# Normalization per tile at the end of the preceding stage; other orders in the heads, the convolution's sums and weight parts, and the gates' bank signal

## The edit

The variance, the power and the normalization of a tile are done tile by tile at the end of the preceding stage, in three places (after the first attention, after the experts of layer 0, after the convolution); the next stage begins with the transposition, in other banks in the experts. The degrees' power moves to GpSimd's work in the experts, and the row of degrees is broadcast through DRAM and no longer by a product. In the heads VectorE's copies of the normalized rows come before the first sums of squares, GpSimd's self loops come later, and the first projections wait for the low part of the rows only at their third pass. In the convolution the product with the adjacency matrix goes tile by tile for its first two blocks, the products to rows of the first three tiles begin with all blocks but the last, GpSimd splits the weights in parts and only after the hidden rows, and ScalarE rounds some weights later. In the experts the banks are signalled free by one early instruction, and the gates are made by one multiplication.

```diff
@@ -38,6 +38,7 @@
 assert GROUPS == 5 and GROUP * EP < 2 ** FIELD and (GROUP - 2) % UNROLL == 0 and GROUPS * GROUP == CHUNKS
 
 PASSES = ((0, 0), (1, 0), (0, 1))
+TILE_PASSES = ((0, 0), (0, 1), (1, 0))
 
 GH, GO = 4, 64
 LEAK = 0.2
@@ -153,6 +154,28 @@
     for t in range(T):
         nc.vector.tensor_scalar(dst[:, t, :], src[:, t, :], w.mv[:, t, 0:1], w.rstd[:, t:t + 1],
                                 ALU.subtract, ALU.mult).then_inc(done, 1)
+
+
+def tile_variance(nc, own, w, src, t, done):
+
+    tile_moments(nc, own, w, src, t)
+    own.settle()
+    nc.vector.bn_aggr(w.mv[:, t, :], w.stats[:, t, :]).then_inc(done, 1)
+
+
+def tile_deviations(nc, own, w, eps, var_ready, done):
+
+    for t in range(T):
+        own.eng.wait_ge(var_ready, t + 1)
+        own.add(nc.gpsimd.tensor_single_scalar(w.rstd[:, t:t + 1], w.mv[:, t, 1:2], eps, ALU.add))
+        own.settle()
+        nc.gpsimd.tensor_tensor(w.rstd[:, t:t + 1], w.rstd[:, t:t + 1], w.minus_half[:, t:t + 1], ALU.pow).then_inc(done, 1)
+
+
+def tile_standardize(nc, own, w, src, dst, t, rstd_ready):
+
+    own.eng.wait_ge(rstd_ready, t + 1)
+    own.add(nc.vector.tensor_scalar(dst[:, t, :], src[:, t, :], w.mv[:, t, 0:1], w.rstd[:, t:t + 1], ALU.subtract, ALU.mult))
...
@@ -305,11 +329,7 @@
             own.settle()
             nc.gpsimd.tensor_tensor(bias, bias, shift, ALU.add)
 
-            deviation(nc, own, g, 1, 1e-5)
-            pool_eng.wait_ge(degrees, 1)
-            nc.gpsimd.tensor_single_scalar(g.deg[:], g.deg[:], 1.0, ALU.add).then_inc(degrees, 1)
-            pool_eng.wait_ge(degrees, 2)
-            nc.gpsimd.tensor_tensor(g.deg[:], g.deg[:], g.minus_half[:], ALU.pow)
+            tile_deviations(nc, own, g, 1e-5, tile_var, tile_rstd)
 
         @block.vector
...
@@ -469,7 +489,12 @@
                 to = g.x1[:, t]
                 own.add(nc.vector.scalar_tensor_tensor(to, agg[:, b].rearrange("p h o -> p (h o)"), 0.0, to, ALU.max, ALU.add))
                 own.settle()
-                tile_moments(nc, own, g, g.x1, t)
+                tile_variance(nc, own, g, g.x1, t, tile_var)
+
+            def standard(t):
+
+                dve.wait_ge(tails_mm, 3)
+                tile_standardize(nc, own, g, g.x1, g.xn, t, tile_rstd)
 
             dve.wait_ge(rows_in, 16)
             for t in (0, 1, 3, 2):
@@ -486,12 +511,15 @@
                     finish(t - 2)
                 if t == 3:
                     negated_scores(t + 1)
+                    standard(t - 3)
             weigh(T - 1)
             finish(T - 2)
+            for t in range(1, T - 1):
+                standard(t)
             finish(T - 1)
-            all_moments(nc, own, g)
+            standard(T - 1)
             dve.wait_ge(edges_mm, T)
-            nc.vector.tensor_reduce(g.deg[:], aux[1][0:R, DEG:DEG + T * T].rearrange("p (t s) -> p s t", t=T), AX.X, ALU.add).then_inc(degrees, 1)
+            nc.vector.tensor_reduce(g.deg[:], aux[1][0:R, DEG:DEG + T * T].rearrange("p (t s) -> p s t", t=T), AX.X, ALU.add)
 
         @block.scalar
...
@@ -885,7 +913,6 @@
                 nc.gpsimd.memset(xT_parts[part][:, :, N:NF].bitcast(F32), 0.0).then_inc(pads, 1)
             pool_eng.wait_ge(pads, 2)
 
-            pool_eng.wait_ge(xn_ready, T)
             for m in range(3):
                 pool_eng.wait_ge(w_hi, m + 1)
                 rest(nc.gpsimd, w[0][m], raw[0][m]).then_inc(w_lo, 1)
@@ -907,17 +934,18 @@
                 split_weights(i * 2 + 2, 0)
                 split_weights(i * 2 + 3, 1)
             if not top2:
-                deviation(nc, own, g, nth + 1, 1e-5)
+                own.add(nc.gpsimd.tensor_single_scalar(g.deg[:], g.deg[:], 1.0, ALU.add))
+                own.settle()
+                own.add(nc.gpsimd.tensor_tensor(g.deg[:], g.deg[:], g.minus_half[:], ALU.pow))
+                tile_deviations(nc, own, g, 1e-5, tile_var, tile_rstd)
 
         @block.vector
         def _(dve):
             own = Own(dve, vec)
-            standardize(nc, own, g, nth, g.x1, g.xn, xn_ready)
             for k in range(KB):
                 dve.wait_ge(xt_hi, k + 1)
...
@@ -936,6 +964,7 @@
             hidden_rest(0, 0)
             for m in range(3):
                 split_weights(1, 1, m, first=True)
+            nc.vector.memset(cand[:], 0.0).then_inc(rt_free, BANKS)
             hidden_rest(0, 1)
 
             dve.wait_ge(gate_in, GATE_IN)
@@ -957,10 +986,8 @@
 
             def make_gates(source):
 
-                for b in range(BANKS):
-                    at = slice(2 * b, min(2 * b + 2, T))
-                    nc.vector.tensor_tensor(gate[:, at], source[:, at], sums[:, at].unsqueeze(2).to_broadcast([R, at.stop - at.start, E]),
-                                            ALU.mult).then_inc(rt_free, 1)
+                own.add(nc.vector.tensor_tensor(gate[:], source[:], over_experts(sums), ALU.mult))
+                own.settle()
 
             if not top2:
                 make_gates(prob)
@@ -1097,8 +1125,8 @@
 
             for k in range(KB):
                 for t in range(T):
-                    pe.wait_ge(xn_ready, t + 1)
-                    mm = nc.tensor.transpose(fm[k][:, t // 4, t % 4 * R:(t % 4 + 1) * R], g.xn[:, t, k * P:(k + 1) * P], g.ident[0:R, 0:R])
+                    to = rt[1 + k][:, t * R:(t + 1) * R] if t < 4 else (rt[0], aux)[k][:, 0:R]
+                    mm = nc.tensor.transpose(to, g.xn[:, t, k * P:(k + 1) * P], g.ident[0:R, 0:R])
                 mm.then_inc(xt_mm, 1)
             if top2:
...
@@ -1116,7 +1144,8 @@
                     if first:
 
                         pe.wait_ge(xt_hi, KB)
-                        pe.wait_ge(xt_lo, f + 1)
+                        if f and top2:
+                            pe.wait_ge(par_ready, 1)
                     if not first:
                         pe.wait_ge(fm_free, e * 4 + (2 * m + f - 1))
...
         @block.sync
         def _(sp):
+            sp.dma_start(dinv_nodes.rearrange("t r -> r t"), g.deg[:], allow_slow_non_contiguous=True).then_inc(dinv_out, 16)
+            sp.wait_ge(dinv_out, 16)
+            sp.dma_start(dinv_row[:, 0:N], spread(dinv_nodes.rearrange("t r -> (t r)"), R)).then_inc(dinv_in, 16)
             with sp.Fori(0, H - 1) as h:
                 for m in (WK, WQ, WV, WO):
...
@@ -1311,6 +1340,9 @@
                     qk_low(0, what, f)
             weights_low(0, WV)
             weights_low(0, WO)
+            for t in range(T):
+                at = slice(t * R, (t + 1) * R)
+                nc.gpsimd.tensor_tensor(g.edges[:, t, at], g.edges[:, t, at], g.ident[0:R, 0:R], ALU.add).then_inc(loops_added, 1)
             with pool_eng.Fori(0, H - 1) as h:
                 next_head(h + 1)
             for t in range(T):
@@ -1320,11 +1352,6 @@
         @block.vector
         def _(dve):
             own = Own(dve, vec)
-            standardize(nc, own, g, nth, g.x1, g.xn, xn_ready)
-            dve.wait_ge(consts, 9)
-            nc.vector.tensor_tensor(dinv_diag[:, 0:N].rearrange("p (t j) -> p t j", t=T),
-                                    g.ident[0:R, 0:R].unsqueeze(1).to_broadcast([R, T, R]),
-                                    g.deg[:].unsqueeze(2).to_broadcast([R, T, R]), ALU.mult).then_inc(diag_ready, 1)
             for k in range(KB):
                 dve.wait_ge(xt_hi, k + 1)
                 for c, at in ((0, slice(0, 4 * R)), (1, slice(4 * R, N))):
@@ -1333,9 +1360,17 @@
             dve.wait_ge(proj_hi, 1)
             nc.vector.tensor_tensor(projT[1][:].rearrange("p k m -> p (k m)"), rt[0][:],
                                     projT[0][:].rearrange("p k m -> p (k m)").bitcast(F32), ALU.subtract).then_inc(proj_lo, 1)
-            dve.wait_ge(dinv_mm, 1)
-            for c in range(2):
-                nc.vector.tensor_copy(dinv_row[:, c * CH:(c + 1) * CH], rt[1 + c][0:R, 0:CH]).then_inc(dinv_mm, 1)
+            dve.wait_ge(consts, 9)
+            own.add(nc.vector.tensor_copy(g.xn_parts[0][:], g.xn[:]))
+            own.settle()
+            own.add(rest(nc.vector, g.xn_parts, g.xn))
+            own.add(nc.vector.tensor_copy(feature0[:], g.xn[:, :, 0:1]))
+            own.settle()
+            own.add(nc.vector.memset(g.xn_parts[0][:, :, 0:1].bitcast(F32), 1.0))
+            own.add(nc.vector.memset(g.xn_parts[1][:, :, 0:1].bitcast(F32), 0.0))
+            dve.wait_ge(bias_in, 48)
+            for t in range(T):
+                nc.vector.tensor_tensor(g.att[:, t], g.xn[:, t], bo[:], ALU.add).then_inc(out_free, 1)
 
             def sum_squares(h, what):
 
@@ -1349,18 +1384,7 @@
                     rest(nc.vector, q_sum_parts, q_sum).then_inc(q_sum_ready, 1)
 
             sum_squares(0, 0)
-            dve.wait_ge(bias_in, 48)
-            dve.wait_ge(xn_ready, T)
-            for t in range(T):
-                nc.vector.tensor_tensor(g.att[:, t], g.xn[:, t], bo[:], ALU.add).then_inc(out_free, 1)
-            own.add(nc.vector.tensor_copy(g.xn_parts[0][:], g.xn[:]))
             sum_squares(0, 1)
-            own.settle()
```

(156 more changed lines are left out.)

21 lines of the change are left out of this document (8 added, 13 removed).

## The computation

```python
x += attention_over_edges(ln(x)) + mixer(ln(x))          # layer 0: edges, degrees
xn = ln(x)
x += sum_e gate0[e] * (relu(bn(relu(bn(xn @ W1[e])) @ W2[e])) @ Wo[e] + bo[e])   # 8 experts, softmax
xn = ln(x)                                               # layer 1
att = xn + bo + sum_h linear_attention(xn, proj, Wq[h], Wk[h], Wv[h], Wo[h])     # 8 heads
att = affine_ln(att); att = affine_ln(att + relu(att @ F1 + b1) @ F2 + b2)
c = adj @ xn;             h = relu(c @ G1 + g1)          # adj = D^-1/2 (A + I) D^-1/2
c = adj @ h;              h = relu(c @ G2 + g2)
c = adj @ h;              h = relu(c @ G3 + g3)
x += att + h @ Gfc + bfc
xn = ln(x)
x += sum_e gate1[e] * (three_layers(xn, e))              # 6 experts, best two by router
```

## Where the time went without the edit

| what | value |
|---|---|
| time, median of 3 | 774.9 us (774.6 to 775.15) |
| profiled execution: time, span | 773.37 us, 771.4 us |
| busy: TensorE, its weight loads | 684.6 us (89%), 656.8 us (85%) |
| busy: VectorE, ScalarE, GpSimd | 492.3 us (64%), 375.1 us (49%), 229.4 us (30%) |
| granted TensorE clock, mean | 0.942 of full speed |

### One profiled run, no edit

One profiled execution on the slowest core, in us unless ns is written; L12 is line 12 of the kernel. 1 busy time (PEld: TensorE's weight loads), 2 busy tenths in 40 slices (PEclk: granted clock), 3 DMA queues, 4 the chain that ended last, 5 costly groups with the idle time before them and its releaser, 6 DMA issues. The chain is left out here.

```text
span 771.4 us, 12929 instructions
## 1 busy us (share of the span) xinstructions
PE 684.6 (89%) x4745; PEld 656.8 (85%) x4745; DVE 492.3 (64%) x994; ACT 375.1 (49%) x633; POOL 229.4 (30%) x186
## 2 busy tenths in 40 slices
PE   6997997999599998769999999999786999888985
PEld 5896997899589997669999999999776788878984
DVE  7999996999366564685465556547735533646653
ACT  7975573864155555354465556546221321243551
POOL 0030040000263430564464364455522201062420
PEclk9998998899689999988999999999798999988999
DMA  4000001000062200010111021010055000032100
GB/s 133 9 2 0 1 2 65 1 1 2 3 204 83 68 14 1 29 48 15 61 48 47 28 61 34 27 34 1 1 145 154 1 1 1 0 104 69 41 1 33
DMA packets 30823, 30.32 MB, mean 39 GB/s; under 512 B 4371, under 2 KB 29130, under 8 KB 30660
## 3 DMA queue, kind: packets, MB, share of 16 engines
q1 hardware_dynamic: 30785, 29.81, 12.8%
HBM read 29.15 MB, written 0.65 MB: 39 GB/s over the span
## 5 line engine op out<-in xcount | busy, mean ns | idle before, releaser
L617 PE MATMUL count_cnt<-count_src_space,count_dst_space 125*125 125x313 bf16 x800 | 112.2, 302 | 8.6 <-DVE count_src_space L340 6.1
L617 PEld LDWEIGHTS count_cnt<-count_src_space,count_dst_space 125*125 125x125 bf16 x800 | 108.6, 139 | 11.7 <-DVE count_src_space L340 7.4
L106 DVE TENSOR_TENSOR ffn_hid_lo<-ffn_hid,ffn_hid_hi 128x628 fp32r<-128x628 f32 x56 | 51.1, 915 | 72.0 <-ACT ffn_hid L1067 72.0
L337 DVE TENSOR_SCALAR count_dst_space<-count_node_no,count_dst_f 125x626 bf16<-125x626 f16 x160 | 54.2, 378 | 0.6 <-PE count_cnt L617 0.6
L168 POOL TENSOR_SCALAR g_rstd<-g_mv 125x5 f32<-125x5 f32 x6 | 1.4, 241 | 175.6 <-DVE g_mv L139 175.6
L106 POOL TENSOR_TENSOR heads_w_lo<-first_head_raw,heads_w_hi 128x512 fp32r<-128x512 f32 x32 | 47.3, 1491 | 21.0 <-ACT heads_w_hi L1438 21.0
L106 POOL TENSOR_TENSOR heads_kT_lo<-heads_kT,heads_kT_hi 128x628 fp32r<-128x628 f32 x16 | 24.7, 1544 | 66.3 <-ACT heads_kT L1459 66.3
L514 ACT ACTIVATE count_src_space<-count_away,count_field,count_neg_field 125x314 bf16<-125x314 f16 x75 | 42.6, 641 | 3.6 <-PE count_cnt L617 3.6
L1067 ACT ACTIVATE ffn_hid_hi<-ffn_fm,g_affine 128x628 fp32r<-128x628 f32 x32 | 28.0, 874 | 30.6 <-PE ffn_fm L1134 29.3
L106 POOL TENSOR_TENSOR ffn_w_lo<-ffn_raw,ffn_w_hi 128x512 fp32r<-128x512 f32 x21 | 28.6, 1372 | 44.1 <-DVE ffn_w_hi L929 44.1
L106 POOL TENSOR_TENSOR ffn_w_lo<-first_w,ffn_w_hi 128x512 fp32r<-128x512 f32 x21 | 27.3, 1307 | 40.6 <-DVE ffn_w_hi L929 37.1
(11 more groups left out here) (388 smaller groups left out, 1940.0 us busy)
## 6 DMA issues: line engine op xcount, KB each, us to landing
first_w<-in_L_ffn_expert_w SPq DMA_DIRECT2D x9, 256.0 KB, 4.6
ffn_raw<-in_L_ffn_expert_w SPq DMA_DIRECT2D x9, 256.0 KB, 3.0
first_w<-in_L_ffn_W SPq DMA_DIRECT2D x8, 256.0 KB, 3.7
ffn_raw<-in_L_ffn_W SPq DMA_DIRECT2D x8, 256.0 KB, 2.7
first_head_raw<-in_L_mix_Wk SPq DMA_DIRECT2D x8, 256.0 KB
first_head_raw<-in_L_mix_Wq SPq DMA_DIRECT2D x8, 256.0 KB
first_head_raw<-in_L_mix_Wv SPq DMA_DIRECT2D x8, 256.0 KB
first_head_raw<-in_L_mix_Wo SPq DMA_DIRECT2D x8, 256.0 KB, 3.3
```

What stands on the lines that cost most here:

```text
L106: return engine.tensor_tensor(lo[at], whole[at], hi[at].bitcast(F32), ALU.subtract)
L337: ins = nc.vector.tensor_scalar(hot_dst[:, i, :], node_no[:], dst_f[:, c:c + 1], None, ALU.is_equal)
L617: mm = nc.tensor.matmul(cnt[t][0:R, 0:LO], hot_dst[:, i, t * R:(t + 1) * R], hot_src[:, i, 0:LO], start=first, stop=last)
```

## Measured

New time over old: 0.964, so faster.

| | before | after |
|---|---|---|
| time, median | 775.02 us (774.6 to 776.83) | 747.63 us (746.08 to 748.36) |
| profiled execution: time, span | 773.37 us, 771.4 us | 747.23 us, 745.5 us |
| TensorE busy | 684.6 us (89%) | 677.3 us (91%) |
| span less TensorE's busy time | 86.8 us | 68.2 us |
| granted clock, mean | 0.942 | 0.951 |

The ratio is 0.964 (0.9617 to 0.9662), 27.4 us less, and so more than the 17.4 us forecast. Of the 25.9 us by which the span fell, 18.6 us are idle time of TensorE (86.8 - 68.2) and 7.3 us are shorter busy time, with 4,741 matmuls in place of 4,745.

What follows compares the result with a forecast made beforehand. TensorE, busy 89% of the span, was taken as the bound, with five waits on its path. Gains of 3.5 + 6 + 4 + 2.5 + 2 = 18 us, 17.4 kept, gave 757.5 us, range 751 to 764.

Steps and rivals of the forecast that it cites:

- its sum of 18 us: Sum of the gains forecast: expert starts 3.5, convolution's hidden rows 6, heads 4, gates 2.5, output rows 2 us; 17.4 kept.
- five waits of TensorE: Normalized tiles at both expert starts 10.9 us, convolution's first hidden rows 5.8, first key features 4.1, gates 3.3, output rows 2.4.
- Starts of the two expert stages by normalizing per tile, 3.5 us: Both expert stage starts: only the last tile's power stays exposed, normalization leaves the drain; 3.5 of 10.9 us gained.
- 0.5 us estimated: Normalization per tile: the power of one column, from about 0.17 us a column and 0.3 us fixed.
- Convolution, 6 us for the hidden rows and 2 us for the output rows: Convolution: later weight split and sums from first tiles gain 6 us; output rows begun with three of four blocks, 2 us.
- Heads, 4 us for VectorE's copies of the rows ahead of the first sums of squares: Heads: VectorE copies the normalized rows while it used to idle, against the 4.1 us key-feature wait; 4 us gained.
- The rival, that these copies would hold up the first head: First head: copies and additions hold TensorE as long as gains elsewhere together, stage-end chains lengthen; about 778 us, slower 0.03.
- Gates' bank signal, 2.5 us: Experts: bank signal comes early, but the next expert's remainder stays behind the gates on VectorE; 2.5 of 3.3 us gained.

## Afterwards

### Why the time fell by more than predicted

The change takes waits of TensorE away one by one, and the parts nearly add up. Put back alone in the changed kernel (747.63 us), they cost: the gates' bank signal 6.1 us, the late weight parts of the convolution 5.7, VectorE's order in the heads 5.3, TensorE's order in the convolution 3.9, ScalarE's copy of the gates 1.8. With all five put back, the kernel took 771.68 us, 3.3 us under the one before. Together that is 26.1 of the 27.4 us. The main cause of the gain is these five orders, some 24 us. By the traces the whole change has two parts: TensorE's idle time fell from 86.8 to 68.2 us (18.6 us), and its busy time from 684.6 to 677.3 us (7.3 us) for almost the same matmuls, as the mean granted clock rose from 0.942 to 0.951. With the five orders put back the idle time was 86.8 us again. The traces of the five runs show how much longer the touched stage became, and what of that is idle and what is busy time (us, one trace each; the busy share varies from execution to execution with the clock):

| put back alone | stage | longer | idle | busy |
|---|---|---|---|---|
| the gates' bank signal | second experts | 4.2 | 1.8 | 2.3 |
| VectorE's order in the heads | heads | 5.2 | 4.3 | 0.9 |
| the weight parts early | convolution | 6.6 | 3.2 | 3.5 |
| TensorE's old order | convolution | 4.3 | 3.1 | 1.2 |
| ScalarE's copy of the gates | both experts | 6.9 | 3.8 | 3.1 |

The 10.0 us between the forecast and the measurement are, in timed runs, 3.6 us of the bank signal, 1.8 of ScalarE's copy, 1.6 of the convolution and 1.3 of the heads, less 0.2 at the starts, with 0.6 us that the forecast kept back from its sum of 18 us and 1.3 us that no single run shows.

- *Direction and places.* The prediction was faster by 17.4 us, through five waits of TensorE. The direction and all five places were right. The time lay below the range, whose low end was 751 us. That the idle time fell by 18.6 us, near the 18 us that the forecast's terms sum to, is partly chance: new waits took back what the starts gave, and a wait without a term went too.
- *Starts of the two expert stages by normalizing per tile, 3.5 us.* Right: with all other parts put back 3.3 us remained, and in that trace TensorE's gap before the first experts fell from 7.07 to 4.64 us and before the second from 3.83 to 2.93 us, together 3.3 us. That the idle time of the whole span still equals that of the kernel before, 86.8 us, is due to other places in that trace, most of it to the heads with 1.9 us more. In the changed kernel the second gap is 4.37 us, as TensorE's new order in the convolution lengthens it. The power of one column took 0.57 us against 0.5 us estimated.
- *Convolution, 6 us for the hidden rows and 2 us for the output rows.* Right in mechanism, short in size. VectorE's subtraction stood for 4.62 us beside GpSimd's split of 2,048 columns and takes 0.69 us without it. GpSimd's split and ScalarE's rounding of the weights early again cost 5.7 us together, TensorE's old order 3.9 us: 9.6 us where 8 were forecast. Of the stage's 10.0 us, 8.3 are idle time and 1.7 busy time, its granted clock now 1.00.
- *Heads, 4 us for VectorE's copies of the rows ahead of the first sums of squares.* It was 5.3 us. The copies went where VectorE had idled, as forecast. The stage's busy time also fell by 4.3 us from before to after, but only 0.9 us of busy time came back with this order; the rest belongs to what else changed or to the clock of these executions. The rival, that these copies would hold up the first head, fails: the first product with the key features begins 3.3 us earlier with the new order.
- *Gates' bank signal, 2.5 us.* The term most in error: 6.1 us by the timed runs. The forecast took the wait of 3.3 us for the gates less something for the next expert's remainder, which VectorE makes behind them. That part was nearly right (3.26 us gone, 1.24 us new). Left out was what follows the wait: with the signal put back the 30 matmuls behind the wait ran at a granted clock of 0.54 and took 6.1 us, and without the wait they take 3.54 us at 1.00. The stretch gives 4.6 us by the trace.
- *ScalarE's copy of the gates, no term.* An omission. The profile before had waits of 5.2 us for hidden rows, 4.2 us of them behind that copy, and the prediction did not follow the order of ScalarE. Put back alone, the copy cost 1.8 us by the median, which is not clear of noise; its wait of 4.2 us was back in the trace.

So the step that failed is pricing each wait by its own length only: the sum put what the lower clock costs behind a wait at nothing, and the wait behind ScalarE's copy as well. In its place the runs showed busy time that fell by 7.3 us beside the 18.6 us of idle time, and 6.1 us for the gates' signal where 2.5 were forecast. The price behind a wait is not fixed, though. After the same wait (3.25 to 3.26 us) the 30 matmuls took 6.1 us in the traces of the kernel before and of the signal put back, but 3.65 us at full clock with all five orders back; there TensorE's clock was low behind a wait of 2.00 us instead, where the kernel before kept the full clock. What decides this is not shown. The Trainium skill, in "TensorE: Matmul & The Clock Gate", Part 1: The HAM clock gate, states that the engine's clock has two levels, 1.2 and 2.4 GHz, and that idle time puts it at the lower one. The spacing in the traces agrees with two levels: pairs of 256-column matmuls are 0.43 us apart at the lower clock and 0.235 us apart at the full one.

Left open: 1.5 us of the bank signal's 6.1 us, the 4.2 us wait for ScalarE's copy that cost only 1.8 us in the timed median, and why the clock falls behind one wait and not behind an equal one.

### What to carry to other kernels

Where TensorE is busy nine tenths of the span, list its waits and price each as a range: from the gap alone to the gap plus what the matmuls behind it lose at the lower clock, by the spacing of equal matmuls at either clock. Here that range was 3.3 to 5.8 us for one wait. Look also at what another engine's queue puts ahead of the instruction that ends the wait: giving one copy, one signal or one split another place in its engine's order gave 2 to 6 us each here. Before such a move, see whether the instruction stands stretched beside another engine's long one, since the stretch goes away with the overlap.

### What was not expected of the hardware

- One VectorE subtraction of 512 columns took 0.69 us alone and 4.62 us beside GpSimd's split of 2,048 columns that had begun 0.48 us earlier; it ended 0.54 us after the split. The size of that stretch was known from the trace before, where it ended 0.55 us after the split; what was new is that it looks like waiting out GpSimd's instruction and not like a slower rate. The Trainium skill, in "SBUF — State Buffer", section "Who interferes with whom", says that a VectorE instruction with two inputs in SBUF and a GpSimd instruction that reads SBUF exclude each other, the later one standing until the earlier is done; the ends at 569.90 and 570.44 us agree.
- What came behind the wait of 3.26 us for the gates cost nearly as much again with the signal put back alone: 24 of the 30 matmuls ran at the lower clock, and all 30 took 2.57 us more than without the wait. With all five orders back the same wait cost nothing behind it: the 30 matmuls took 3.65 us.
- With ScalarE's copy put back, waits of 4.2 us came back in the trace while the timed median moved by 1.8 us. The traced execution was the slowest of its five (756.94 us, clock 0.939); the other four had a clock of 0.955 to 0.957, above the 0.949 to 0.953 of the kernel after.
